# Graph network on Trainium2: 30 and 2 filler matmuls instead of 11 and 14, and new turns between the two graphs

### Which function is being tuned?

```python
h = relu(layernorm(x)); x = x + L0(h, adj)   # attention, one head, width 128
h = relu(layernorm(x)); x = x + L1(h, adj)   # attention, four heads of width 32
h = relu(layernorm(x)); x = x + L2(h, adj)   # sigmoid attention by kind of edge
h = relu(layernorm(x)); x = x + L3(h, adj)   # three rounds of a gated cell (GRU)

# L0 (L1 the same for each head):
Wh = h @ W.T; s1 = Wh @ a1; s2 = Wh @ a2
e = leaky_relu(s1[:, :, None] + s2[:, None, :], 0.2)
att = softmax(where(adj == 0, -inf, e), axis=-1)
out = att @ Wh
# L2:
e0 = leaky((h * a0) @ h.T)                    # e1, e2, e3 for other kinds of edge
out = sigmoid(where(adj == 1, e0, -big)) @ h + bias
# L3, three rounds:
m = h @ weight[i]; aggr = A.T @ m; h = gru_cell(aggr, h)
```

### Which lines change?

The fillers at the start become 30 and those behind the products of the heads 2. The lists of turns of VectorE, ScalarE and TensorE are replaced; that of GpSimd stays. The steps themselves, and their order within a graph, stay as they are.

```diff
-WARM_UP = 11
-KEEP_WARM = {"heads": 14, "norm1": 8, "turned1": 4, "norm2": 6, "turned2": 3}
+WARM_UP = 30
+KEEP_WARM = {"heads": 2, "norm1": 8, "turned1": 4, "norm2": 6, "turned2": 3}
...
     "vector": (
-        6, 6, 14, 6, 1, 3, 3, 5, 9, 2, 1, 11, 1, 1, 15, 2, 5, 2, 2, 1, 1, 1, 3, 7, 7, 1, 1, 2, 3, 1,
-        8, 7, 4, 2, 1, 1, 1, 1, 2, 3, 1, 3, 1, 2, 2, 10, 5, 3, 2, 4, 1, 2, 1, 2, 1, 6, 1, 2, 6, 2,
-        4, 2, 1, 6, 1, 4, 1, 1, 2, 2, 3, 2, 1, 3, 1, 1, 5, 2, 1, 4, 1, 1, 2, 1, 3, 5, 1, 1,
+        6, 2, 2, 1, 3, 1, 2, 1, 7, 6, 1, 1, 1, 1, 1, 2, 1, 3, 8, 1, 2, 6, 7, 2, 1, 1, 1, 2, 2, 1,
+        2, 1, 2, 1, 1, 1, 10, 1, 1, 1, 2, 1, 2, 1, 1, 1, 1, 1, 1, 10, 1, 7, 5, 1, 6, 1, 1, 2, 1, 1,
+        2, 2, 1, 5, 1, 4, 2, 2, 1, 1, 1, 2, 1, 1, 1, 1, 5, 5, 2, 1, 1, 3, 1, 8, 2, 2, 2, 1, 2, 1,
+        1, 2, 1, 2, 2, 1, 2, 2, 1, 1, 1, 4, 1, 2, 5, 2, 1, 4, 2, 1, 4, 1, 1, 5, 2, 1, 2, 1, 2, 4,
+        1, 2,
     ),
     "scalar": (
-        2, 1, 3, 1, 3, 1, 3, 6, 1, 2, 6, 3, 1, 4, 14, 4, 3, 1, 2, 2, 9, 3, 4, 1, 2, 9, 1, 11, 1, 2,
-        1, 2, 1, 1, 4, 1, 3, 9, 6, 4, 2, 2, 2, 2, 2, 2, 3, 3, 2, 2, 1, 1, 2, 2, 3, 5,
+        3, 1, 2, 1, 4, 1, 2, 5, 1, 1, 3, 1, 3, 1, 4, 1, 2, 2, 1, 1, 4, 1, 2, 2, 7, 3, 1, 1, 1, 2,
+        1, 4, 1, 4, 4, 1, 1, 1, 5, 3, 1, 4, 1, 8, 1, 2, 1, 2, 1, 1, 4, 2, 2, 1, 1, 7, 5, 1, 1, 2,
+        2, 3, 2, 2, 3, 2, 2, 1, 1, 2, 1, 2, 3, 2, 1, 1, 1, 5, 1,
     ),
     "tensor": (
-        3, 1, 1, 2, 1, 1, 7, 6, 1, 2, 5, 6, 7, 1, 3, 2, 3, 1, 6, 3, 4, 5, 1, 7, 1, 3, 1, 2, 4, 1,
-        4, 5, 1, 4, 6, 1, 1, 6, 1, 1, 3, 1, 4, 3, 1, 4, 3, 1, 2, 1, 2, 6, 1, 1,
+        4, 4, 8, 3, 1, 2, 5, 3, 2, 1, 1, 1, 1, 2, 2, 1, 2, 1, 4, 1, 1, 6, 1, 1, 3, 1, 1, 1, 4, 3,
+        1, 2, 1, 5, 1, 2, 1, 2, 4, 1, 1, 4, 3, 4, 1, 1, 5, 1, 2, 4, 1, 3, 5, 1, 2, 3, 1, 4, 5, 1,
+        2, 7, 1, 1,
     ),
```

### What did one profiled run look like?

How to read it: one execution, slowest core, us unless ns; L and a number is a source line. 1 busy time by engine, 2 the same in 40 slices (tenths; PEclk the granted TensorE clock), 3 DMA queues, 4 the chain that set the end, 5 groups by cost and what they waited for, 6 DMA issues and landing times.

```text
span 169.2 us, 2792 instructions; the slowest of 8 cores (165.1 to 169.2 us)
## 1 busy us (share of the span) xinstructions
PE 141.9 (84%) x953; PEld 101.1 (60%) x953; DVE 135.3 (80%) x410; ACT 109.4 (65%) x228; POOL 33.2 (20%) x45
## 2 busy tenths in 40 slices
PE   6449889699997775786777799796999999999992
PEld 2133558686844354765555554392888778888872
DVE  0087599998799999999999967978977686686681
ACT  3000259996569697899999984827627665575630
POOL 2072000019820000000000540713050233031100
PEclk9975999999999978599999999999999999999999
DMA  4899810000000000000000000000000000000004
GB/s 95 241 305 338 281 61 0 4 0 0 6 0 0 2 0 0 0 4 0 4 0 0 8 0 0 4 2 0 0 4 0 0 0 0 0 0 4 0 0 124
DMA packets 4622, 6.28 MB, mean 37 GB/s; under 512 B 256, under 2 KB 2304, under 8 KB 4608
## 3 DMA queue, kind: packets, MB, share of 16 engines
q1 hardware_dynamic: 4464, 5.84, 11.0%
q10 hardware_dynamic: 144, 0.27, 0.8%
HBM read 5.58 MB, written 0.52 MB: 36 GB/s over the span
## 4 chain that ended last, share of the span: by engine, by line
PE 48%; DVE 35%; DMA 4%; ACT 4%; POOL 3%; issue 3%; DVEq 0%
DVE probs L633 11%; DVE probs L623 11%; PE bank L886 6%; PE bank L1050 5%; PE bank L1049 5%; PE bank L1052 5%; DMA xin<-in_x 4%; PE bank L1076 3%; PE bank L1035 3%; PE bank L950 3%; PE bank L1079 3%; POOL rstd L355 3%; PE bank L938 2%; PE bank L916 2%; DVE stats L593 2%
## 5 line engine op out<-in xcount | busy, mean ns | idle before, releaser
L938 PE MATMUL bank<-ident,probs 128*128 128x128 f32 x160 | 26.2, 297 | 9.4 <-ACT probs L413 9.2
L633 DVE SCALAR_TENSOR_TENSOR probs<-spread,s_lift,probs 128x512 f32<-128x512 f32 x40 | 29.8, 756 | 0.0
L355 POOL TENSOR_TENSOR rstd<-var_eps,power 128x4 f32<-128x4 f32 x8 | 11.4, 1419 | 90.8 <-DVE var_eps L607 90.8
L413 ACT ACTIVATE probs<-probs,shift 128x512 f32<-128x512 f32 x40 | 28.9, 723 | 0.3
L623 DVE CUSTOM_DVE_ANT_0 probs<-spread,mask 128x512 f32<-128x512 f32 x40 | 27.2, 695 | 1.9 <-ACT spread L405 1.9
L938 PEld LDWEIGHTS bank<-ident,probs 128*128 128x128 f32 x160 | 19.4, 153 | 14.6 <-issue 8.3
L422 ACT ACTIVATE pT<-bank 128x512 f32<-128x512 f32 x40 | 23.4, 597 | 1.4 <-PE bank L938 1.2
L399 ACT ACTIVATE hT<-bank 128x512 f32<-128x512 f32 x8 | 4.7, 591 | 17.8 <-PE bank L916 17.7
L886 PE MATMUL bank<-ones_h 128*128 128x512 bf16 x56 | 16.0, 432 | 0.0
L593 DVE BATCH_NORM_STATS2 stats<-xin 128x6 f32<-128x128 f32 x16 | 4.1, 290 | 8.3 <-DMA xin<-in_x 8.1
L886 PEld LDWEIGHTS bank<-ones_h 128*128 128x128 bf16 x56 | 6.2, 112 | 7.6 <-issue 4.4
(11 more groups left out here) (160 smaller groups left out, 314.3 us busy)
## 6 DMA issues: line engine op xcount, KB each, us to landing
adj_i<-in_adj SPq DMA_DIRECT2D x8, 256.0 KB, 9.8
adjt_i<-in_adj_t SPq DMA_DIRECT2D x2, 1024.0 KB, 13.0
weights_sb<-in_weights SPq DMA_DIRECT2D x1, 579.0 KB, 11.2
xin<-in_x SPq DMA_DIRECT2D x2, 256.0 KB, 9.0
out<-pT SPq DMA_DIRECT2D x2, 256.0 KB, 2.3
weights_sb<-in_weights ACTq DMA_DIRECT2D x1, 261.0 KB, 4.7
```

What stands on the lines that cost most here:

```text
L355: g.tensor_tensor(p.rstd[:], p.var_eps[:], power[:], op=ALU.pow).then_inc(p.rstd_ready, 1)
L413: s.activation(row, row, ACT.Exp, bias=p.shift[:, head, c:c + 1], accum_out=p.den[:, head, c:c + 1]).then_inc(p.probs_ready, 1)
L633: v.scalar_tensor_tensor(row, p.spread[:, max(head - 1, 0), :], p.s1_lift[:, head, c:c + 1], row, ALU.min, ALU.subtract, reverse1=True).th ...
L938: last = t.transpose(p.banks[unit % 2][:, j * P:(j + 1) * P], p.probs[:, unit // 4 % 2, unit % 4, j * P:(j + 1) * P], ident[:])
```

### What were the times without the change?

| stage of core 6, us | PE busy | DVE busy | ACT busy | granted TensorE clock |
|---|---|---|---|---|
| 0 to 2 | 0.67 | 0.00 | 0.82 | 1.00 |
| 4 to 6 | 2.00 | 0.00 | 0.00 | 1.00 |
| 8 to 10 | 0.00 | 1.75 | 0.00 | 1.00 |
| 10 to 12 | 1.17 | 1.78 | 0.00 | 0.57 |
| 12 to 14 | 2.00 | 1.72 | 0.00 | 0.50 |
| 14 to 16 | 2.00 | 1.93 | 0.00 | 0.50 |
| 16 to 18 | 2.00 | 0.84 | 0.00 | 0.72 |
| 18 to 20 | 1.31 | 0.95 | 0.60 | 1.00 |
| 32 to 44 | 10.96 | 10.39 | 10.42 | 1.00 |
| 44 to 58 | 13.05 | 13.77 | 8.54 | 1.00 |
| 58 to 72 | 9.00 | 14.00 | 12.23 | 0.76 |
| 93 to 122 | 24.65 | 24.35 | 19.38 | 1.00 |

### Faster or slower?

Run time went up by 1.3%.

The changed kernel takes 174.38 us (median of 20 runs), the kernel before 171.62 us in the same session. The ratio is 1.0133, with a 95% interval of 1.0111 to 1.0155.

What follows compares the result with a forecast made beforehand. TensorE's queue was taken to hold back the start, then VectorE to become the limit; 172.0 - 2.9 us of VectorE idle time, new waits counted as nothing, gave 169.1, rounded to 169.2 us, range 166.6 to 172.4.

Steps and rivals of the forecast that it cites:

- The added fillers fill an idle gap and end near 11 us: TensorE at the start: 30 fillers, about 15 at half price, end near 11 us and cost nothing; taken as likely.
- The first transposes start near 12.9 us instead of 17.75: TensorE, graph 0: 2 fillers instead of 14, at 0.40 us each, gain TensorE 4 to 5 us at the front.
- 2.9 us of VectorE's idle time goes at the front: VectorE up to its first maximum: idle time of 1.16 + 1.71 = 2.9 us can be taken out.
- The new turns may close some waits between 93 and 122 us and open others; I count this as nothing: Finer alternation, 122 turns on VectorE for 88, may close and open waits from 93 to 122 us; counted as nothing.
- VectorE is the limit from 72 to 93 us, so only its idle time before that can be taken out: VectorE, busy 21.00 of 21.00 us from 72 to 93, becomes the limit; only earlier idle time can go.
- The way to a slower kernel, in which the clock stays low through all 30 fillers and the in-order engines then wait for each other in the middle, at about 173.5 us: Low clock makes head products 3.8 us late, engines wait mid-kernel: about 173.5 us; chance of slower 0.14.

### Why was the prediction wrong?

The main cause of the slower kernel is the new order of the steps behind graph 0's second norm. With that part of the new turns undone, and the new fillers and the new order at the front kept, the kernel took 168.65 us: 0.9888 of the kernel before (0.9856 to 0.9920), where the whole change is at 1.0133 (1.0111 to 1.0155). Below, "median core" is the median of the eight cores of a profiled execution.

- **The added fillers fill an idle gap and end near 11 us: right.** All 30 took 9.61 us on the slowest core, 0.32 each (0.44 at the low clock, 0.24 at the full one), and ended at 10.94 us. The head products started at 11.29 us, behind VectorE and not behind the fillers.
- **The first transposes start near 12.9 us instead of 17.75: right.** They started at 12.56 us on the slowest core, and between 10.7 and 12.65 us on all eight.
- **2.9 us of VectorE's idle time goes at the front: nearly right in size, wrong in what it takes.** Up to graph 0's second norm VectorE was idle for 8.1 us and not 10.5 (median core), 2.4 us less. The prediction gave this to the fillers, which free TensorE. With the new fillers and the old turns the kernel stayed at 1.0011 of before: the old list puts graph 1's first norm, with a wait for its rows and one for GpSimd, ahead of graph 0's first maximum on VectorE. The gain at the front needs the new turns too.
- **The new turns may close some waits between 93 and 122 us and open others; I count this as nothing: this is the step that failed.** The term was put at nothing, was looked for only behind 93 us, and measured 4.0 us. The new turns with the old fillers took 177.06 us, 1.0376 of before. In the changed kernel VectorE's idle time rose from 1.9 to 4.9 us between graph 0's second norm and its third (about 31 to 94 us), for which the sum had no term at all, and from 5.5 to 6.5 from there to graph 1's last norm (to about 126 us). Together that is 4.0 us against the 2.4 us won at the front. The sum for a median core, 4.0 - 2.4 = 1.6 us, agrees with the measured spans (169.0 us for 167.4).
- **VectorE is the limit from 72 to 93 us, so only its idle time before that can be taken out: right, but read on one side only.** On core 0 VectorE had no wait over 0.25 us from 44 us to graph 0's third norm at 94 us. An engine that never waits there has nothing to win and everything to lose, and a new order can only add waits. It added 1.46 us for graph 1's values and 1.34 us for graph 0's turned sums.
- **The way to a slower kernel, in which the clock stays low through all 30 fillers and the in-order engines then wait for each other in the middle, at about 173.5 us.** Its second half happened, its first did not. That the time came out close to it (174.38) is luck in the number.

With the late part of the turns put back the kernel gained 1.9 us (1.1%) where the prediction summed 2.9, so the rest of the sum had the right direction and about two thirds of its size.

How the loss splits, by runs:

- *From graph 0's third norm on.* With the old order put back from there alone the kernel was at 1.0007 of before, 1.2% below the changed one, and the stage from that norm to graph 1's last norm took 30.7 us for 32.0. In the new order TensorE ran graph 1's four score products of the sigmoid layer (3.67 us) between graph 0's first and second sum; that these products are what costs was not tried alone.
- *Between the second and the third norm, the clock.* TensorE waited 4.29 us for ScalarE, which had waited 4.61 us for VectorE. The granted clock fell from 1.00 to 0.61 and 0.71 in the ten microseconds from 45 us on (core 0), and 8 fillers took 3.42 us instead of 1.89. With 18 fillers in that wait the clock stayed at 1.00 up to 66 us, the kernel fell to 1.0061 of before, and VectorE's idle time in the stage fell from 4.9 to 3.4 us. The Trainium skill ("TensorE: Matmul & The Clock Gate", Part 1) says that the clock is set by how busy TensorE has been recently; the trace agrees, with TensorE busy for 1.90 of the 5 us in which it fell, and for 4.68 in the run in which it did not.
- *Between the second and the third norm, the order.* With those 18 fillers 3.4 us of idle time are left for 1.9 before. Two waits of VectorE that the kernel before does not have are then left on all eight cores: 0.88 us for ScalarE's `probs`, and 0.86 us for graph 1's values. With the old order put back from the second norm on both are gone, and the idle time is 1.8 us. Whether the list of VectorE or that of TensorE does it was not separated.
- *The slowest core.* The metric is the slowest of eight, and it rose more than the median: 172.3 us for 168.9, against 169.0 for 167.4. Either mend shrinks the distance between the two: it is 3.3 us in the changed kernel, 1.3 us with the 18 fillers (169.7 and 168.4), and 1.7 us with the old order from the third norm on (169.4 and 167.7). Falls of the clock, which do not hit all cores alike, go with it. With 3 more fillers behind graph 0's first transposes (1.0138 of before) the three slowest cores, 171.9 to 172.4 us, waited 2.65 to 2.67 us for graph 0's turned sums, where the others waited 1.35 at most, and took 32.9 us from graph 0's third norm to graph 1's last, where the others took 32.0. Their clock was low in parts of 72 to 93 us and of 118 to 130 us.
- *The low clock at the front.* In the five kernels with the new fillers and the new front, 5 of 40 cores had a low clock in real work between about 12 and 22 us, and in three of the profiled executions such a core was the slowest (171.2, 170.8 and 170.7 us). It adds to single executions but is not the main cause: the kernel at 0.9888 has the same fillers and the same order up to there.

### What carries over to other kernels?

A gain at the front reaches the end only if every later stage keeps its length, so cut both traces at the same few events and compare each engine's idle time stage by stage before a new order is taken whole. When a list of turns is laid out anew, take over the part that wins and leave the rest as it was: here the new front with the old remainder gave 0.9888 where the whole gave 1.0133. Where an engine has no idle time, a new order of its steps can only add some, so the term for new waits is not nothing there: here it was 3.0 us in a stage in which VectorE had been idle for 1.9 of 57.8 us.

### What did the runs show of the hardware?

The cores of one chip, which run the same program, get their low clock at different times. Before the change the granted clock fell to 0.50 between 8 and 11 us and rose again between 12 and 17 us on seven cores. On core 4 it was 1.00 up to 22 us. Graph 0's first transposes started between 11.2 us (core 4) and 17.6 us. That goes with the clock and with the load of `x`, which VectorE could first read at 4.8 to 5.3 us on the four cores that started earliest and at 7.8 to 8.3 us on the others.

In the kernel before, the 14 fillers stood in that stretch and took the low clock in place of the work. With 2 of them, on the one core where the clock still fell (14 to 21 us), it was fp32 work that ran at half speed (two 128x512 products took 1.82 us there, for 1.13 on core 6 before), and that core reached graph 0's second norm after 34.85 us for a median of 31.3. About 1 us of this it had lost already ahead of the fall: its first transposes started at 12.56 us for a median of 11.5. The Trainium skill ("TensorE: Matmul & The Clock Gate", Part 1) says that the chip's window for this is free-running and does not start with the kernel; the spread between the cores agrees with that.

At the start the granted clock in the profile does not tell the rate. On core 6 it reads 1.00 for the first ten microseconds of the kernel before, while 11 fillers of 512 columns take 4.87 us, 0.44 each, where 8 fillers at the full clock take 1.89 us in the same kernel, 0.24 each.
